# Attention keys and values: windows expanded before the projection, or projected once and gathered after it

### What does this kernel compute?

```python
x = x + _L0_attn_ref(_layernorm(x), Wq, Wk, Wv, Wo)
# D_MODEL 128, N_HEADS 16, N_KV_HEADS 4, HEAD_DIM 64, T 256, sink S = 4, window W = 32
Q = (X @ Wq).reshape(b, t, 16, 64)
K = repeat((X @ Wk).reshape(b, t, 4, 64), 4, axis=2)
V = repeat((X @ Wv).reshape(b, t, 4, 64), 4, axis=2)
logits = einsum('bthd,bshd->bhts', Q / 8, K)
M = causal & ((j < 4) | (j >= i - 31))        # i: query, j: key
P = softmax of logits over the keys with M
Y = einsum('bhts,bshd->bthd', P, V).reshape(b, t, 1024) @ Wo
```

### Which lines change?

Keys and values are projected once per token: 2 key items and 2 value items per block. The keys go to `kd` with zeros at both ends, and DVE copies the overlapping windows from there to `k_sb` (`key_windows`, in q = 4 and 5). The values go to `vd`, once for each of two halves h with the other half zero; the SP queue stores them to `v_rows` in DRAM and loads the windows from there to `v_sb` as overlapping rows of 1 KB, the sinks and then three groups of three pairs; `mix` waits for its group. The zeros for the border rows in `v_rows` are sent once, in the first stage, behind the stores of the normalised rows. The order of the items becomes V, K, Q. The copies to windows and the clears of `v_sb` on GpSimd are gone; the clears of `k_sb` are spread.

```diff
-PADS, V_PADS = 8, 4
+PADS = 8
...
+        v_rows = nc.dram_tensor("v_rows", [2 * NBLK * 2 * XAW, 256], F32)
...
-        xa_h, xa_l, win_h, win_l, q_sb, k_sb, v_sb, y_sb, scores, probs, probsT, rowmax, rowsum, rowinv, wo_T = shared_place(
-            ("xa_hi", [P, 2, XAW], R32), ("xa_lo", [P, 2, XAW], R32),
-            ("win_hi", [P, 2, QB, 2, KEYS], R32), ("win_lo", [P, 2, QB, 2, KEYS], R32),
+        xa_h, xa_l, kd, vd, q_sb, k_sb, v_sb, y_sb, scores, probs, probsT, rowmax, rowsum, rowinv, wo_T = shared_place(
+            ("xa_hi", [P, BC], R32), ("xa_lo", [P, BC], R32),
+            ("kd", [P, 2, 2, XAW], F32), ("vd", [P, 2, TPB, 2, 2, HD], F32),
...
+        zero_rows = y_in[:, 1, 0:2, :].rearrange("p t d -> p (t d)")
...
-        def overlapped(x, s):
...
-            first = x[:, s, 0:WK]
-            return bass.AP(first.tensor, first.offset, [list(first.ap[0]), [QW, QB], [1, WK]])
+        def overlapped(x):
...
+            first = x[:, :, 0:WK]
+            return bass.AP(first.tensor, first.offset, [list(first.ap[0]), list(first.ap[1]), [QW, QB], [1, WK]])
...
+        def zero_values(sp):
+            sp.wait_ge(sem("zero_rows_set"), 1)
+            for h in range(2):
+                for first, count in ((0, LEFT), (LEFT + T, XAW - LEFT - T)):
+                    each = 2 * NBLK
+                    sp.dma_start(bass.AP(v_rows, (h * each * XAW + first) * 256, [[256, count], [XAW * 256, each], [1, 256]]),
+                                 zero_rows[0:count, :].unsqueeze(1).broadcast_to([count, each, 256])).then_inc(
+                        sem("v_zero"), 16)
...
         def moe_sp(sp, n, st, m):
...
+            if n == 0:
+                zero_values(sp)
...
+                sp.wait_ge(sem("v_zero"), 16 * 4)
...
         def attn_items(i):
...
-            return ((), (), ("Q0", "Q1"), ("Q2", "Q3"), ("Q4", "K0", "V0"), ("Q5", "K1", "V1", "V2"),
-                    ("Q6", "K2", "V3", "V4"), ("Q7", "K3", "V5", "V6"), ("K4", "K5", "V7", "V8"))
+            return ((), (), ("V0", "V1"), ("K0", "K1"), ("Q0", "Q1"), ("Q2", "Q3"), ("Q4", "Q5"), ("Q6",), ("Q7",))
...
+        VG = 3
...
+        def v_windows(i, s, h, first, count, width, step):
...
+            at = ((h * NBLK + i) * 2 + s) * XAW + first
+            return bass.AP(v_rows, at * 256, [[256, width], [step * 256, count], [1, 256]])
...
         def attn_sp(sp, n, st, m):
-            pass
+            sp.wait_ge(sem("v_zero"), 16 * 4)
+            for i in range(NBLK):
+                sp.wait_ge(sem(st + "_proj_act"), evacuated(NI * i + 2, False))
+                for s in range(2):
+                    for h in range(2):
+                        at = ((h * NBLK + i) * 2 + s) * XAW + LEFT
+                        sp.dma_start(bass.AP(v_rows, at * 256, [[256, P], [P * 256, 2], [1, 256]]),
+                                     vd[:, h, 2 * s:2 * s + 2, :, :, :].rearrange("p t a h d -> p t (a h d)")).then_inc(
+                            sem(st + "_v_out"), 16)
+                sp.wait_ge(sem(st + "_v_out"), st.at("_v_out", 64 * (i + 1)))
+                if i >= 2:
+                    sp.wait_ge(sem(st + "_y"), st.at("_y", QB * (i - 1)))
+                for s in range(2):
+                    for h in range(2):
+                        sp.dma_start(v_sb[HD * h:HD * h + SINK, i % 2, s, :, :, :].rearrange("p q a c -> p q (a c)"),
+                                     v_windows(i, s, h, LEFT, QB, SINK, 0)).then_inc(sem(st + f"_v_in{i % 2}0"), 16)
+                for g in range(QB // VG):
+                    for s in range(2):
+                        for h in range(2):
+                            sp.dma_start(
+                                v_sb[HD * h + SINK:HD * h + HD, i % 2, s, VG * g:VG * g + VG, :, :].rearrange(
+                                    "p q a c -> p q (a c)"),
+                                v_windows(i, s, h, QW * VG * g, VG, WK, QW)).then_inc(sem(st + f"_v_in{i % 2}{g}"), 16)
...
         def attn_pool(pool, n, st, m):
...
-            for x in (xa_h[:, :, 0:LEFT].bitcast(F32), xa_l[:, :, 0:LEFT].bitcast(F32),
-                      xa_h[:, :, LEFT + T:XAW].bitcast(F32), xa_l[:, :, LEFT + T:XAW].bitcast(F32),
+            for x in (kd[:, :, :, 0:LEFT], kd[:, :, :, LEFT + T:XAW], vd[:, 0, :, :, 1, :], vd[:, 1, :, :, 0, :],
...
-            def windows(i, side):
-                w, x = ((win_h, xa_h), (win_l, xa_l))[side]
-                pool.wait_ge(sem(st + "_xl"), st.at("_xl", i + 1))
-                if i:
-                    pool.wait_ge(sem(st + "_proj"), st.at("_proj", NI * i))
-                for s in range(2):
-                    for at, k, src in ((0, SINK, x[:, s, LEFT:LEFT + SINK].unsqueeze(1).broadcast_to([P, QB, SINK])),
-                                       (SINK, WK, overlapped(x, s))):
-                        both = [P, QB, 2, k]
-                        pool.tensor_tensor(w[:, s, :, :, at:at + k], src.bitcast(F32).unsqueeze(2).broadcast_to(both),
-                                           one[:, :].unsqueeze(2).unsqueeze(3).broadcast_to(both), ALU.mult).then_inc(
-                            sem(st + "_win"), 1)
...
             def normal(u):
...
-            windows(0, 0)
-            windows(0, 1)
-            pool.wait_ge(sem(st + "_win"), st.at("_win", 8))
-            for par in range(2):
-                for h in range(2):
-                    pool.memset(v_sb[HD * (1 - h):HD * (2 - h), par, :, :, :, HD * h:HD * h + HD], 0.0).then_inc(
-                        sem(st + "_v_pad"), 1)
-                    pool.wait_ge(sem(st + "_v_pad"), 2 * par + h + 1)
...
-                    if q in (1, 2) and i + 1 < NBLK:
-                        windows(i + 1, q - 1)
...
         def attn_act(act, n, st, m):
             def enter(i):
...
-                act.activation(xa_h[:, :, LEFT:LEFT + T], banks[7][:, :].rearrange("p (s t) -> p s t", s=2),
-                               ACT.Copy).then_inc(sem(st + "_xh"), 1)
+                if i:
+                    act.wait_ge(sem(st + "_proj"), st.at("_proj", NI * i))
+                act.activation(xa_h[:, :], banks[7][:, :], ACT.Copy).then_inc(sem(st + "_xh"), 1)
...
             def project(i, item):
...
-                    view = bank[:, :].rearrange("p (s a h d) -> p s a h d", s=2, a=2, h=2)
-                    if j == 0:
-                        act.wait_ge(sem(st + "_v_pad"), st.at("_v_pad", min(2 * i + 2, V_PADS)))
+                    view = bank[:, :].rearrange("p (t a h d) -> p t a h d", t=2, a=2, h=2)
+                    if i:
+                        act.wait_ge(sem(st + "_v_out"), st.at("_v_out", 64 * i))
...
-                        rows = slice(HD * h, HD * h + HD)
-                        ins = act.activation(v_sb[rows, i % 2, :, j, :, HD * h:HD * h + HD], view[rows, :, :, h, :],
-                                             ACT.Copy)
+                        ins = act.activation(vd[:, h, 2 * j:2 * j + 2, :, h, :], view[:, :, :, h, :], ACT.Copy)
...
             def exponent(u):
...
-                if item == "Q0":
+                if item == ITEMS[0]:
...
-                if item == "K0":
-                    pe.wait_ge(sem(st + "_win"), st.at("_win", 8 * i + 8))
-                if kind == "Q":
-                    c = slice(QCOL + j * P, QCOL + (j + 1) * P)
-                    ins = three(pe, bank[:, :], ah[:, c], al[:, c], xa_h[:, :, LEFT:LEFT + T], xa_l[:, :, LEFT:LEFT + T])
-                elif kind == "K":
-                    p2, third = j // 3, j % 3
-                    c = slice(KCOL + p2 * P, KCOL + (p2 + 1) * P)
-                    k = slice(6 * third, 6 * third + 6)
-                    wh, wl = (w[:, :, :, 0, :].rearrange("p s q k -> p (s q) k")[:, k, :] for w in (win_h, win_l))
-                    ins = three(pe, bank[:, 0:6 * KEYS], ah[:, c], al[:, c], wh, wl)
+                if kind == "V":
+                    c = slice(VCOL, VCOL + KVH * HD)
+                    for t in range(2):
+                        tok = slice((2 * j + t) * P, (2 * j + t + 1) * P)
+                        ins = three(pe, bank[:, t * 256:(t + 1) * 256], xa_h[:, tok], xa_l[:, tok], ah[:, c], al[:, c])
...
-                    c = slice(VCOL, VCOL + KVH * HD)
-                    for s in range(2):
-                        wh, wl = (w[:, s, j, :, :].rearrange("p a k -> p (a k)") for w in (win_h, win_l))
-                        ins = three(pe, bank[:, s * 256:(s + 1) * 256], wh, wl, ah[:, c], al[:, c])
+                    first = (QCOL if kind == "Q" else KCOL) + j * P
+                    c = slice(first, first + P)
+                    ins = three(pe, bank[:, :], ah[:, c], al[:, c], xa_h[:, :], xa_l[:, :])
...
             def score(u):
...
-                    pe.wait_ge(sem(st + "_proj_dve"), evacuated(NI * (i + 1), True))
+                    pe.wait_ge(sem(st + "_win"), st.at("_win", 2 * (i + 1)))
...
             def mix(u):
...
+                if q % VG == 0:
+                    per = 128 if q == 0 else 64
```

(42 more changed lines are left out.)

### What did one profiled run look like?

One profiled execution on the slowest core, in us unless ns is written; L12 is line 12 of the kernel. 1 busy time (PEld: TensorE's weight loads), 2 busy tenths in 40 slices (PEclk: granted clock), 3 DMA queues, 4 the chain that ended last, 5 costly groups with the idle time before them and its releaser, 6 DMA issues.

```text
span 1111.2 us, 17701 instructions
## 1 busy us (share of the span) xinstructions
PE 804.7 (72%) x5436; PEld 702.1 (63%) x5436; DVE 551.8 (50%) x1640; ACT 492.8 (44%) x1315; POOL 472.3 (42%) x484
## 2 busy tenths in 40 slices
PE   1589994678787978649999295998046987789840
PEld 0489993457666676449999265987023555589740
DVE  4735555565645455464555536211579834521117
ACT  0056662245444443206666122876028632168730
POOL 2266652632412312206674203777264311077751
PEclk9999997699898999858999655999568987579985
DMA  3369993000000000046998223987200001259852
GB/s 112 113 205 323 312 309 118 0 1 1 1 1 1 1 1 1 29 152 209 319 323 290 78 67 117 295 273 222 81 0 1 1 1 39 95 167 306 247 150 61
DMA packets 64124, 139.57 MB, mean 126 GB/s; under 512 B 10010, under 2 KB 39075, under 8 KB 64032
## 3 DMA queue, kind: packets, MB, share of 16 engines
q1 hardware_dynamic: 54048, 119.80, 33.3%
q0 software_dynamic: 9984, 18.65, 5.9%
HBM read 124.77 MB, written 15.47 MB: 126 GB/s over the span
## 4 chain that ended last, share of the span: by engine, by line
PE 45%; DVE 23%; POOL 14%; issue 9%; DMA 5%; ACT 2%; SPq 1%; POOLq 0%; DVEq 0%; ACTq 0%
PE bank L499 7%; PE bank L496 6%; PE bank L508 6%; POOL xg L335 5%; POOL y_rows L342 5%; PE bank L933 3%; PE bank L923 2%; DVE stats L279 2%; DMA xg<-xn_rows,gidx 2%; PE bank L899 2%; PE bank L447 2%; DVE oh_b L610 2%; DVE k_sb L998 2%; DVE sh_tok L662 2%; PE bank L1244 2%
## 5 line engine op out<-in xcount | busy, mean ns | idle before, releaser
L499 PE MATMUL bank<-xt,weights 128*128 128x128 f32 x1248 | 246.3, 280 | 0.9 <-ACT xt L398 0.7
L508 PE MATMUL bank<-hid,weights 128*128 128x128 f32 x1248 | 242.2, 277 | 0.0
L335 POOL DMA_INDIRECT xg<-xn_rows,gidx x156 | 153.1, 982 | 195.3 <-DVE gidx L616 129.9
L499 PEld LDWEIGHTS bank<-xt,weights 128*128 128x128 f32 x1248 | 195.4, 198 | 2.1 <-ACT xt L398 1.3
L508 PEld LDWEIGHTS bank<-hid,weights 128*128 128x128 f32 x1248 | 191.0, 194 | 0.4 <-DVE hid L637 0.4
L342 POOL DMA_INDIRECT y_rows<-yo,sidx x156 | 157.3, 1008 | 71.2 <-issue 42.8
L637 DVE SCALAR_TENSOR_TENSOR hid<-bank,weights,act_ring 128x128 f32<-128x128 f32 x312 | 109.3, 350 | 114.6 <-ACT act_ring L409 114.0
L409 ACT ACTIVATE act_ring<-bank,weights 128x128 f32<-128x128 f32 x312 | 114.7, 368 | 73.9 <-DVE hid L637 43.4
L644 DVE COPY yo<-bank 128x128 f32<-128x128 f32 x156 | 44.6, 286 | 164.2 <-PE bank L515 164.2
L267 POOL TENSOR_TENSOR rstd<-var_eps,neghalf 128x4 f32<-128x4 f32 x32 | 34.0, 1062 | 212.6 <-DVE var_eps L284 212.6
L496 PE MATMUL bank<-xt,weights 128*128 128x128 f32 x624 | 122.8, 279 | 1.3 <-ACT xt L398 0.7
(11 more groups left out here) (226 smaller groups left out, 1547.2 us busy)
## 6 DMA issues: line engine op xcount, KB each, us to landing
weights<-glu_pack SPq DMA_DIRECT2D x78, 772.5 KB
weights<-mlp_pack SPq DMA_DIRECT2D x78, 514.5 KB
y_in<-y_rows SPq DMA_DIRECT2D x32, 256.0 KB, 5.2
xn_rows<-xm_tok SPq DMA_DIRECT2D x16, 256.0 KB, 2.2
xg<-xn_rows,gidx POOLq DMA_INDIRECT x156
y_rows<-yo,sidx POOLq DMA_INDIRECT x156
x_tok<-x_in SPq DMA_DIRECT2D x4, 256.0 KB, 3.8
out<-x_tok SPq DMA_DIRECT2D x4, 256.0 KB, 2.3
```

The source lines that it names most:

```text
L335: pool.indirect_dma_start(out=xg[:, slot, :], out_offset=None, in_=xn_dram.ap()[:, :], in_offset=bass.IndirectOffsetOnAxis(ap=gidx[:, j:j ...
L499: nc.tensor.matmul(banks[k % 4][:, 0:TS], wt[:, slot, o:o + P], xt[:, j % 2, :], start=True, stop=True).then_inc(sem(st + "_up"), 1)
L508: nc.tensor.matmul(YD[j % 2], wt[:, j % WSLOTS, o:o + P], hid[:, k % 4, :], start=c == 0, stop=c == HC - 1).then_inc(sem(st + "_dn"), 1)
```

### How long did it take before?

| what | value |
|---|---|
| median of 3 runs | 1112.09 us (1108.58 to 1112.85) |
| the profiled execution's own time | 1112.95 us |
| span of the profile | 1111.2 us, granted clock 0.857 |
| PE busy | 804.7 us (72%) |
| DVE busy | 551.8 us (50%) |
| ACT busy | 492.8 us (44%) |
| POOL busy | 472.3 us (42%) |
| DMA in slices 8 to 15 of 40 | 0 tenths |
| attention stage | about 196 to 461 us of the span |

### Faster or slower?

The edit saved 5.0% of the run time.

The changed kernel takes 1057.23 us (median of 10 runs, 1052.59 to 1060.28) against 1112.26 us before (10 runs, 1108.58 to 1118.87): ratio 0.950, 95% interval 0.9475 to 0.9524, 55.0 us less. The forecast was 1061 us, range 1047 to 1076.

The account below looks back on a forecast made before the run. It took the opening's serial chain and, in the loop, projection items above a 3.15 us per-pair chain floor as the bound; savings of 15 (opening) + 33 (three blocks) + 3 (block 0) = 51 us gave 1061 us, range 1047 to 1076.

Parts of the forecast that it names:

- without most of its items a pair falls towards the 3.15 us of the last block: Attention loop: floor of 3.15 us per pair without projections; with one or two query items 3.5 to 4.3 us.
- the five pairs take 22.5 us: Pairs from q=4 to the next block: about 22.5 us instead of 33.7, 11 us less, three times.
- the opening saves 15 us: Start of the attention stage: low half to first score takes 15 to 17 us instead of 31.4, saving about 15 once.
- block 0 gains 11 us like the others, and 3 us more because the window expansions are gone from its first pairs: Block 0 of the attention stage: 11 us less in its five pairs, some 3 us more in its first pairs.
- stores and read-back are off the path: Value rows, about 3.3 MB a block: stored and read back without delaying the path, V0 and V1 a block ahead.
- the zeros go out while the first router works: First stage: the zeros are sent during the first router's work; the sum had no term for them.
- the last block stays as it is: Last block of the attention stage, which has no projections: unchanged, as are the output projections.

### Why was the prediction right?

The main cause. The stage goes through each block of two sequences in nine pairs (a pair is one group of queries of both sequences), and in these pairs TensorE also projects the next block, item by item: one item fills one PSUM bank with queries, keys or values. Of the 55 us, 44 lie in the three blocks beside which the next block is projected, 16 in the opening, and about 6 were given back (4.5 ahead of the stage, 1.2 in the last block). The last five pairs of such a block took 33.7 us before and 18.9 us after. 8.8 of these 14.7 us are busy time of TensorE (26.75 to 17.95 us), because fewer tokens are projected twice; the rest is idle time of TensorE (6.9 to 1.0 us), nearly all of it waits until VectorE had emptied a key item's bank, 6.0 us. Runs show both parts. With all items kept and only the key items put last in their pair the five pairs took 29.2 us, 4.4 less, with TensorE as busy as before (27.0 us). With matmuls of as many columns as the removed ones put back into the changed kernel they took 24.65 us, 5.7 more, all of it busy, and the kernel 1077.96 us. That is 10 of the 14.7 us; the other 4.6 are known only from the busy times and waits of the two traces.

How the wait arises. Projections use two banks in turn, and TensorE's instructions run in the order of the program. Before, up to four items stood in a pair; the third item needs the bank of the first and the fourth that of the second, and VectorE emptied a key bank only behind centring and the sums. Transposes and `mix` stood behind the blocked item. The change leaves at most two items in a pair, so no item needs a bank that was filled in the same pair. The number of items alone isn't what costs. With the keys alone projected once three items stand in each of these pairs, but no key item among them, and the five pairs take 24.35 us with 0.25 idle; with the values alone, two pairs have three items and the others two, none needs the bank of a key item of its own pair, and they take 21.7 us with 1.55 idle. Each part alone removes most of the waiting, and that is why their gains in the five pairs, 9.3 and 12.0 us, don't add up to the 14.7 of both.

The step "without most of its items a pair falls towards the 3.15 us of the last block" was right: three of the five pairs took 9.4 us together, 3.1 each. It held without naming the waits and the work apart; the floor was read from pairs that really run without projections.

The step "the five pairs take 22.5 us" was too careful: 18.9 us. It was 11 us for the two pairs that hold the key windows and 11.5 for the three others. The three others are the larger miss: 3.5 to 4.3 us were allowed for a pair with one or two query items, and with 9.4 us together they cost nothing over the floor, 2.1 us less than forecast. The pairs with the windows took 4.8 us each, not 5.5, which is 1.5 us less. There the term that was mis-sized is the large copy. I scaled a copy out of PSUM by its elements, 534 ns x 1080/384 = 1.5 us, as a bound. The copy from SBUF to SBUF took 711 ns, 0.66 ns per element against 1.39. The Trainium skill, page "VectorE: DVE Perf Modes", section "The perf-mode tier table (the rule you actually need)", lists an fp32 copy within SBUF at twice the basic rate, 1227 ns for 2048 elements, which is 0.60 ns per element; the trace, with 0.66, comes near it.

The step "the opening saves 15 us" was right: 16.0 us. From the low half to the first score it was even 17.5 us (31.4 to 13.9), but the low half itself begins 5.65 us after the rstd instead of 4.2. Two pieces of the change stand there. VectorE's four `xn_tok` instructions, which normalise block 0, took 2.04 us together instead of 1.18, beside GpSimd's new clears of `vd`; they took 2.04 to 2.10 us in all five kernels with these clears and 1.17 to 1.35 in the three without. And a 1.98 us clear of `k_sb` stands ahead of the low half on VectorE, which costs the other 0.6 us.

The step "block 0 gains 11 us like the others, and 3 us more because the window expansions are gone from its first pairs" came out in its sum, 14.8 us, by luck. The five pairs from q=4 on gained 15.5 us (35.6 to 20.1) instead of 11, and the first four pairs gained nothing (17.5 to 18.3 us). GpSimd's expansions did go, but two clears of `k_sb`, 1.98 us each, came into the chain of these pairs on VectorE, and the granted clock there was 0.86 instead of 0.90. What of this took the 3 us back was not tested.

The step "stores and read-back are off the path" was right. No wait of `mix` for a load appears in the attention stage; the loads land within 8.0 us of their issue, and in the opening, where they are tightest, the first `mix` runs at 237.23 us, 21.7 us after the first of them is issued.

The step "the zeros go out while the first router works" was incomplete, and the sum had nothing for it. The four stores of zeros kept the SP queue from 32.95 to 51.2 us, so the first expert load was issued at 52.50 us instead of 46.94 and the attention stage began later. With 32 and 16 rows instead of 31 and 5 the issues took 2.97 us and the first load went out at 46.65 us. The price was about 3 us, from three traces with and three without these stores. Moved behind the first five loads, the same stores delayed the sixth and the kernel took 1065.57 us.

The step "the last block stays as it is" missed by 1.2 us. The granted clock of its last 40 us was 0.96 instead of 1.00 (1.00 is 2.4 GHz). But the run that only put the key items last, with the old items and the old copies, also had 53.6 us there, and so had every other run; the trace before, with 52.3, is the one that stands out. What made the clock fall there stays open.

In sum the terms were -15 for the opening and -36 for the three blocks; the traces show -16 and -44, with +6 elsewhere. Misses of opposite sign partly cancelled: pairs priced too high on one side, the 3 us in block 0 that didn't come and zeros priced at nothing on the other. They left the total 4 us below the forecast. The mechanism of the forecast, fewer items and so shorter pairs and a shorter opening, is what was measured; that the number came so near is in part luck.

### What carries over to other kernels?

When an in-order engine shares a few buffers between helpers of different speed, look at which items of the same round need a buffer back from the slow helper: items that needed a bank back from VectorE cost TensorE 6 us of idle time in five pairs here, and changing the order alone brought back 4.4. Three items in each pair on the same two banks, none behind a key item, left TensorE idle for 0.25 us in the five pairs. Price what a part removes as work and waits apart, for two changes that both remove the same wait don't add up. And price an operation from a row with the same source memory, or call it a bound and give the likelier value.

A DMA that nobody waits for still has a price in the queue that issues it: look at how long the issue itself lasts, and try a row count that divides among the DMA engines; here 32 and 16 rows instead of 31 and 5 cut the issues from 18.25 to 2.97 us.

When work moves to another engine, look for what comes into its place: here the clears of `k_sb` and `vd` took back part of what the removed window expansions gave. And look at the single values behind a mean: 457 ns was the mean of copies of 0.14 to 0.2 us and of 0.95 us.

### What did the runs show of the hardware?

The stores of 31 rows per sequence moved at 24 to 26 GB/s with a DMA share of 0.07, which is about one of 16 engines (0.0625), and the issue that followed each of the two 248 KB stores lasted 6.90 and 9.70 us on the SP queue, though it was for only 40 KB; this is the changed kernel from 41.5 to 51 us:

```profile
41.50:51.00 9.50, 2.89 (x12) 2.71 (x12) 8.23 (x24) 0.00 (x0) 0.00 (x0) 1.00 0.07 25
```

With 32 and 16 rows the stores ran on nearly all engines (DMA share 0.95 and 161 GB/s from 35.1 to 37.9 us, when only they were under way), and those of 32 rows landed in 4.0 us. The Trainium skill, page "DMA: Bandwidth & Descriptors", section "Why a DMA increments its semaphore by 16 and not by 1", says that a copy is split over the largest number of engines, up to 16, that divides the slowest dimension of both sides. By that rule 31 rows go to one engine and 32 to sixteen, and the traces agree: share 0.07 with 31 rows, 0.95 with 32 and 16. That the queue's next issues take so long while such a store drains (18.25 us for the four, 25.07 us beside the expert loads) I had not expected.

VectorE's instructions on SBUF took longer while GpSimd worked. The copy of 72 elements per partition took 139 to 196 ns ten times and 946 to 950 ns six times, each of the six beside GpSimd's multiplication of `probs`, which itself took 1.51 us there against 1.04 us elsewhere. The four `xn_tok` instructions took 2.04 us beside GpSimd's clears of `vd` and 1.18 us in the kernel before, which has none. No run changed this alone, so that the one holds up the other is read from the times side by side.
